# Expert queues cut at 384 and 256 columns, with three tiles' last product moved into the queue's own steps

**Profile.** The page is one execution under the profiler, slowest core; times in us unless marked ns, Lnnn a source line. Parts: engine busy times, 40 slices in busy tenths (PEclk is TensorE's granted clock), DMA queues, the critical chain, the costliest instruction groups (busy, mean ns, idle before and its releaser), DMA issues. The chain is left out here.

```text
span 924.6 us, 26157 instructions
## 1 busy us (share of the span) xinstructions
PE 841.0 (91%) x10839; PEld 740.5 (80%) x10839; DVE 551.5 (60%) x1689; ACT 382.7 (41%) x798; POOL 499.9 (54%) x631
## 2 busy tenths in 40 slices
PE   8579999999979789998999799979877999999996
PEld 7459999999957576787778667866765999999996
DVE  6856655655458936666676834584463565666662
ACT  5334444444315423374446533642342544444441
POOL 1778899666611810781158514873245433446667
PEclk9689999999989899999999999999988899999999
DMA  9844876443140100011001310111012644445543
GB/s 311 159 113 108 264 240 219 128 130 106 48 131 1 44 23 10 3 40 49 9 7 34 95 34 15 34 41 60 28 46 92 203 153 155 126 126 115 112 73 35
DMA packets 75474, 85.95 MB, mean 93 GB/s; under 512 B 9767, under 2 KB 62163, under 8 KB 74332
## 3 DMA queue, kind: packets, MB, share of 16 engines
q1 hardware_dynamic: 61148, 63.74, 23.1%
q0 software_dynamic: 14208, 20.55, 9.6%
HBM read 46.70 MB, written 34.01 MB: 87 GB/s over the span
## 5 line engine op out<-in xcount | busy, mean ns | idle before, releaser
L999 DVE TENSOR_TENSOR e_hid<-e_sg,e_pu 128x320 f32<-128x320 f32 x256 | 124.9, 488 | 159.9 <-ACT e_sg L940 151.8
L940 ACT ACTIVATE e_sg<-e_pg 128x320 f32<-128x320 f32 x256 | 112.0, 438 | 209.6 <-PE e_pg L897 209.2
L282 POOL DMA_INDIRECT queue<-wide_rows,slot x64 | 66.1, 1032 | 69.5 <-DVE slot L478 17.8
L895 PE MATMUL e_pg<-e_xlo,e_whi 128*128 128x320 f32 x256 | 96.6, 377 | 0.9 <-DVE e_xlo L962 0.8
L1091 POOL TENSOR_TENSOR first_rows<-a_inv,a_nmat 128x135 f32<-128x135 f32 (+20 forms) x116 | 58.3, 503 | 68.5 <-DVE a_nmat L1914 60.3
L883 PE MATMUL e_po<-e_expert,e_hid 128*128 128x128 f32 x640 | 83.7, 275 | 1.3 <-DVE e_hid L999 1.3
L883 PE MATMUL e_po<-expert,e_hid 128*128 128x128 f32 x640 | 84.2, 274 | 0.0
L883 PEld LDWEIGHTS e_po<-e_expert,e_hid 128*128 128x128 f32 x640 | 79.9, 191 | 1.8 <-DVE e_hid L999 1.8
L883 PEld LDWEIGHTS e_po<-expert,e_hid 128*128 128x128 f32 x640 | 80.3, 191 | 0.1
L896 PE MATMUL e_pg<-e_xhi,e_wlo 128*128 128x320 f32 x256 | 79.9, 312 | 0.0
L897 PE MATMUL e_pu<-e_xhi,e_whi 128*128 128x320 f32 x256 | 79.6, 311 | 0.0
(11 more groups left out here) (368 smaller groups left out, 2074.5 us busy)
## 6 DMA issues: line engine op xcount, KB each, us to landing
expert<-wexp_in SPq DMA_DIRECT2D x14, 512.0 KB, 4.0
e_expert<-wexp_in SPq DMA_DIRECT2D x14, 512.0 KB, 4.1
line<-blank SPq DMA_DIRECT2D x3, 1310.0 KB
e_xs<-queue SPq DMA_DIRECT2D x12, 327.5 KB, 4.9
e_xs<-line SPq DMA_DIRECT2D x6, 647.5 KB, 6.3
expert<-wexp_in SPq DMA_DIRECT2D x14, 256.0 KB, 2.8
e_expert<-wexp_in SPq DMA_DIRECT2D x14, 256.0 KB, 2.7
queue<-blank SPq DMA_DIRECT2D x2, 1310.0 KB, 9.9
```

Source lines behind the costliest of these rows:

```text
L282: pool.indirect_dma_start(io.queue, bass.IndirectOffsetOnAxis(ap=k.slot[:, j, 1:2], axis=0), k.xn[:, j, :], None, bounds_check=SLOTS - 1, ...
L895: pe.matmul(out, whi[par][:, i, fs], xlo[par][:, cols], start=True, stop=False)
L940: act.activation(sg[n % 2][:], pg[n % 2][:, 0:HALF], ACT.Silu).then_inc(silued, 1)
L999: dve.tensor_tensor(hid[q % 2][:, f, c * HALF:c * HALF + HALF], sg[n % 2][:], pu[n % 2][:, 0:HALF], ALU.mult).then_inc(hidden, 1)
```

**Old kernel.**

| | us |
|---|---|
| median of 3 runs | 927.52 (925.86 to 929.04) |
| the profiled execution, its own time | 926.7 |
| its span | 924.6 |
| TensorE busy in the span | 841.0 (91%) |
| VectorE busy | 551.5 (60%) |
| ScalarE busy | 382.7 (41%) |
| GpSimd busy | 499.9 (54%) |
| TensorE busy from 100 to 200 us (first expert stage) | 100.0 of 100 |
| TensorE busy from 733 to 909 us (second expert stage) | 175.9 of 176 |

**Reference program.**

```python
capacity = 640                        # N / E * 1.25, with N = 4096, E = 8
for k in range(2):                    # the first and the second choice
    eid = top_k_idx[:, k]
    pos = ...                         # place of the token in its expert's queue
    valid = pos < capacity
    disp = jnp.zeros((E, capacity, D)).at[eid, pos_c].add(jnp.where(valid[:, None], x_flat, 0.0))
    gate = jax.nn.silu(jnp.einsum('ecd,efd->ecf', disp, wi_gate))     # F = 512
    up = jnp.einsum('ecd,efd->ecf', disp, wi_up)
    expert_out = jnp.einsum('ecf,edf->ecd', gate * up, wo)
    out = out + jnp.where(valid[:, None], ew[:, None] * expert_out[eid, pos_c], 0.0)

x = x + 0.5 * ffn(layernorm(x))
x = x + attn(layernorm(x))
x = x + 0.5 * ffn(layernorm(x))
```

**Change tried.** The eight steps of a queue no longer work on halves of 320 columns, but four on columns 0 to 383 and four on columns 384 to 639, the same parts in which the rows are transposed and split. The last product of a queue's tiles 0, 1 and 2 (which read columns 0 to 383 alone) is made in steps 5, 6 and 7 of the same queue, that of tiles 3 and 4 in steps 1 and 2 of the next queue; in the last queue tiles 3 and 4 come behind step 7. VectorE takes each tile out in the step in which it is made. From queue 1 on, the next queue's weights are split at steps 0 and 6.

```diff
-HALF = CAP // 2
...
-        sg = [sb(f"sg{i}", [P, HALF]) for i in range(2)]
+        sg = [sb(f"sg{i}", [P, OPEN_TILES * P]) for i in range(2)]
...
+        part_of = lambda n: slice(FIRST_PART, CAP) if n >= FT else slice(0, FIRST_PART)
+        wide = lambda n: part_of(n).stop - part_of(n).start
...
-        DOWN_AT = (2, 3, 4, 5, 6)
+        OWN_AT = (5, 6, 7)
+        REST_DOWN_AT = (1, 2)
         ROWS_AT = lambda q: (2, 4) if q else (6, 7)
         TURN_AT = lambda q: 1 if q else 5
         REST_AT = 1
-        SPLIT_AT = (3, 5)
-        EVAC_AT = (3, 4, 5, 6, 7)
+        SPLIT_AT = lambda q: (0, 6) if q else (3, 5)
...
+        def tile_at(q, n):
+            if n in OWN_AT:
+                return CT * q + OWN_AT.index(n)
+            if q and n in REST_DOWN_AT:
+                return CT * (q - 1) + OPEN_TILES + REST_DOWN_AT.index(n)
+            return None
...
 # TensorE, down(tile)
                 if s == 0:
-                    pe.wait_ge(hidden, NB * q + (NB if q < LAST else FT))
+                    pe.wait_ge(hidden, NB * q + FT)
                     behind(pe, dgot[par], 16 * (q // 2))
-                if q == LAST and s == 2:
+                if s == OPEN_TILES:
                     pe.wait_ge(hidden, NB * q + NB)
...
 # TensorE, gate_up(q, n)
-                c, f = divmod(n, FT)
+                f = n % FT
                 behind(pe, hidden, NB * q + n - 1)
-                cols = slice(c * HALF, c * HALF + HALF)
+                cols = part_of(n)
...
-                    out = bank[n % 2][:, 0:HALF]
+                    out = bank[n % 2][:, 0:wide(n)]
...
 # TensorE, the loop over q and n
-                    if q == LAST and n < CT + 2:
-                        down(CT * (LAST - 1) + n)
-                    elif q and q < LAST and n in DOWN_AT:
-                        down(CT * (q - 1) + DOWN_AT.index(n))
-            for s in range(2, CT):
+                    if tile_at(q, n) is not None:
+                        down(tile_at(q, n))
+            for s in range(OPEN_TILES, CT):
                 down(CT * LAST + s)
...
 # ScalarE
-                    act.activation(sg[n % 2][:], pg[n % 2][:, 0:HALF], ACT.Silu).then_inc(silued, 1)
-                    if q + 1 < NQ and n in SPLIT_AT:
-                        high(q + 1, SPLIT_AT.index(n))
+                    act.activation(sg[n % 2][:, 0:wide(n)], pg[n % 2][:, 0:wide(n)], ACT.Silu).then_inc(silued, 1)
+                    if q + 1 < NQ and n in SPLIT_AT(q):
+                        high(q + 1, SPLIT_AT(q).index(n))
...
 # VectorE
-                    dve.tensor_tensor(hid[q % 2][:, f, c * HALF:c * HALF + HALF], sg[n % 2][:],
-                                      pu[n % 2][:, 0:HALF], ALU.mult).then_inc(hidden, 1)
-                    if q == LAST and n:
-                        evacuate(CT * (LAST - 1) + n - 1)
-                    elif q and q < LAST and n in EVAC_AT:
-                        evacuate(CT * (q - 1) + EVAC_AT.index(n))
+                    dve.tensor_tensor(hid[q % 2][:, f, part_of(n)], sg[n % 2][:, 0:wide(n)],
+                                      pu[n % 2][:, 0:wide(n)], ALU.mult).then_inc(hidden, 1)
                     if not q and n == REST_AT:
                         low_rows(0, 1)
                     if q + 1 < NQ and n in ROWS_AT(q):
                         low_rows(q + 1, ROWS_AT(q).index(n))
-                    if q + 1 < NQ and n in SPLIT_AT:
-                        low_weights(q + 1, SPLIT_AT.index(n))
-            for s in range(2, CT):
+                    if tile_at(q, n) is not None:
+                        evacuate(tile_at(q, n))
+                    if q + 1 < NQ and n in SPLIT_AT(q):
+                        low_weights(q + 1, SPLIT_AT(q).index(n))
+            for s in range(OPEN_TILES, CT):
                 evacuate(CT * LAST + s)
```

**Outcome.** The edit hardly moved the run time (+0.45%).

The changed kernel takes 930.31 us, the median of 35 runs, beside 926.3 us for the kernel before in 35 runs on the same chips: ratio 1.0045, 95% interval 1.003 to 1.006. The prediction was 925.2 us, 2.3 less than the 927.5 known then, with a range of 921.5 to 928.5.

The account below looks back on a forecast made before the run. TensorE was taken to bound both expert stages. Stream and ends gave -1.5 us in the second stage and -0.25 in the first, sum -1.8, rounded up to -2.3 for late rows: 925.2 us, range 921.5 to 928.5.

Parts of the forecast that it names:

- The widths cancel: Products in both expert stages: spacing goes by columns, about 0.18 us at 384 and 0.12 at 256, the same sum.
- The stall at step 5: Each queue: the 256-column step 4 fills only 0.71 of 0.85 us, a stall near 0.14 us, +1.6 us a stage.
- Fewer costly returns to the products: First products behind last products or transposes: 93 slower starts a stage become about 78, -1.2 us a stage.
- The gain at the ends: Stage ends: third tile's wait gone, -0.65 us each; with GpSimd's fewer last stores, 1.9 us off the second stage.
- The late rows: Queue 1's late rows, hidden behind queue 0's new tiles: the sum of -1.8 us rounded up to -2.3.
- stream term: TensorE's stream in each expert stage: fewer returns and longer stalls together, +0.4 us a stage.
- The rival: VectorE's step 0 split and row work release TensorE 0.3 us later per queue: about 935 us; chance of slower 0.14.

**Why the prediction of a small gain was wrong.**

**The main cause.** The change makes steps 3 and 4 of a queue follow each other without a tile between them, and step 4 is one of 256 columns. Step 5 must wait until VectorE has finished the hidden part of the 384-column step 3. That comes 0.88 us after the last product of step 3 has gone through (755.00 to 755.88), and step 4 gives TensorE only 0.72 us of work. With the exposed weight load this costs 0.27 us in each of the 32 queues: a queue takes 12.33 us instead of 12.07. With the last tile of the queue before moved from step 2 to step 3, which puts it between those steps, a queue takes 12.07 us and the kernel 923.5 us, ratio 0.9955 to the kernel before, where the whole change has 1.0045.

**The widths cancel: right.** The argument was that products cost by the column. The next product starts 0.12 us behind one of 256 columns and 0.17 to 0.18 behind one of 384, as forecast. With the widths alone changed the kernel before stays where it was, ratio 1.0007 (0.9986 to 1.0029).

**The stall at step 5: right place, half its size; this is the step that failed most.** The forecast named it, with a release 0.85 us after the products and 0.71 us of cover, 0.14 us a queue against 0.04 before, so 1.6 us a stage. The release is 0.88 and the cover 0.72, a wait of 0.16, so the wait itself was sized well. What the forecast left out is that a wait also undoes the early weight load. In the flow, the weights of the next product are loaded while the last one streams; behind the wait the load and its product start together, and the product after it comes 0.23 us later instead of 0.12. The same 0.23 us pass between the start of such a late load and the second product behind the tiles, which is why the late load is taken for the cause. So the stall costs 0.16 + 0.11 = 0.27 us. Over 16 queues, 0.27 less 0.04 makes 3.7 us a stage, not 1.6. The Trainium skill, in "TensorE: Matmul & The Clock Gate", section "LDWEIGHTS (loading the stationary operand)", gives a load P / 1.2 ns for P columns, 107 ns as an estimate for these 128. The 0.11 us that the trace shows as lost agrees with that, though the record of the load itself is 0.19 us long. The same page, in "Step-by-step: what each phase is for", says that the engine pulls a weight load ahead of running matmuls if it goes to the background weight buffer or to row groups that do not conflict; the trace agrees that loads run ahead, starting 0.12 us before their product.

**Fewer costly returns to the products: wrong.** The forecast counted 93 returns a stage at 0.08 us before and 78 after, because the transposes and a tile come back to back, and took 1.2 us off each stage. But the 0.08 us is paid at any start behind such a block, be it a product's or a tile's: five transposes take 0.46 us up to a product and 0.54 up to a tile. Counted this way both kernels have 93 such starts a stage: queue 0 goes from 2 to 5, the queues between stay at 6, and the last goes from 7 to 4. With the last tile between steps 3 and 4, the kernel takes 923.51 us and a queue 12.07 with the other tile directly behind the transposes, and 923.97 us and 12.08 with it one step later; a saving would have made 0.08 us a queue, so it does not exist.

**The gain at the ends: right, and of about the size.** The forecast was 0.65 us in the first stage, for a wait ahead of the last queue's third tile, and 1.9 in the second, with GpSimd's shorter row of stores. That wait is gone. From the end of the products to the last tile's take-out it is 0.9 us less in the first stage, and to the last store 1.3 us less in the second, where five of GpSimd's stores, 1.85 us apart, run in a row at the end instead of ten.

**The late rows: right, and rather too small.** The forecast took off half a microsecond because queue 0's new tiles hide the wait for queue 1's rows. In the second stage the kernel before loses 0.48 us there (0.63 us between two products where 0.15 is usual) and the changed one nothing; in the first stage the waits for rows are 3.2 us before, in two parts, and 2.9 after, in one. That makes 0.8 in this pair of traces. The part that is gone, 0.57 us, is gone in all four profiled kernels with the new tiles; the part that stays is 2.1 to 2.9 us in the six traces, in no order.

**The sum.** Per stage 3.7 us for the stall and nothing for the returns, less 0.3 us of late rows in the first stage and 0.5 in the second, makes 3.4 and 3.2; the traces show the stream longer by 3.5 and 3.0 us. With 2.2 us back at the ends the measured parts make +4.3 us, beside 4.0 us between the medians. The forecast's stream term was 0.4 us a stage. From there to 3.7 it is the two mistaken terms, 1.2 us for the returns and 2.1 for the stall.

**The rival.** The strongest way to a loss was put down to VectorE, crowded by the weights' split at step 0 and the row work at steps 2 and 4, so that it releases TensorE 0.3 us later in each queue. The loss of 0.27 us a queue is near that price, but its cause is another. It was not the split: with it put back at steps 3 and 5 the kernel keeps its 12.33 us a queue and its ratio is 1.0034 (1.0007 to 1.0061). Moving the row work was not tried. The profile shows VectorE idle for 0.65 us until ScalarE's silu just ahead of the `e_hid` that releases step 5, so nothing stood in its way there: the chain of silu and product itself is what is too long for a narrow step.

**What stays open.** Where the 4 us come from by which the kernel is faster than the one before when the stall is gone is shown only in part. The ends give 2.2 us, and the two waits for late rows that are gone give 1.0 (0.57 and 0.48). The queue itself gives nothing, since it takes 12.07 us in both. The rest, about a microsecond, is not shown and lies within the scatter of the medians. The single traces cannot settle it, because the clock differs between them: from 66 to 73 us TensorE's granted clock is 1.00 in the faster kernel's trace and 0.76 in that of the kernel before, and in the first 3 us of the second stage's products 0.98 against 0.58.

**What to carry to other kernels.**

When steps are cut unequal, the wait that two equal steps just covered must be checked for the pair of a wide step followed by a narrow one: release time of the wide against the length of the narrow. One independent block of work between the two was enough here: both kernels have the same number of such blocks, and moving one of them by a step was worth 0.9%. Put such fillers behind the last wide step first, and read a suspected short stall from the distance of starts and from the weight loads' waits, since the products' own records overlap it.

**What the hardware showed that was not expected.**

- A wait of 0.16 us on TensorE's semaphore cost 0.27: the weight load, which otherwise starts 0.12 us ahead of its product, starts with it, and the next product is 0.11 us later.
- The busy time of TensorE's products hides such a wait fully: the waits of PE had no entry for it in the changed kernel, and those of the weight loads had 6.8 us in 32 times.
- The first start behind a block of 128-column float32 matmuls costs 0.08 us more whatever follows: a product of 320 columns (0.23 for 0.15), of 384 (0.26 for 0.18), of 256 (0.20 for 0.12), or a tile behind transposes (0.54 for 0.46). Ahead of the first product its weight load has a lead of 0.03 us only, and from the load's start to the second product it is 0.23 us at 256 columns, as behind a wait.
